# Graph network on one core: first layer fused by node block, edge tables reordered, ordering loop of 20 columns

### What does this kernel compute?

```python
h = relu(layernorm(x))
x = x + _L0(h)      # concat(h, mean of h[src] over the edges of each dst) @ W + b
h = relu(layernorm(x))
x = x + _L1(h)      # relational convolution, twice: 4 bases, 8 relations, edge norm, self loop
h = relu(layernorm(x))
x = x + _L2(h)      # MACE-like interaction: edge MLP of 4 layers, tensor product, segment sum
h = relu(layernorm(x))
x = x + _L3(h)      # mish(concat(h[src], h[dst], attr) @ W1 + b1), mish(. @ W2 + b2), segment sum, node MLP
```

### Which lines change?

`normalize` can take statistics made earlier, run other work on TensorE first, and leave the transposed h as two bf16 halves. The stages `neighbor_mean`, `transpose_nodes` and `node_stage` of the first layer become one block, `layer0`, that goes block by block: mean, transposition, product, add, statistics for the next norm. Its weights, and the first weight of the next layer, are loaded during the first norm; its product is made of three bf16 products for one of float32. The statistics of the later norms are made by the layer ahead of each. `edge_tables` makes all source products first, then the destination ones; eight gathers, the first attribute and destination loads and the clearing of `total` are issued in it. The ordering loop has 20 columns per pass in place of 4 (PE, ACT and DVE alike; DVE shown). What `EdgeGathers` and `ConvLoad` hold is what `edge_mlp_pass` and `ConvRoom` held before.

```diff
+STRIDE = 20
...
-            with dve.Fori(0, EC // 4) as i:
-                for s in range(4):
-                    j = 4 * i + s
+            with dve.Fori(0, EC // STRIDE) as i:
+                for n in range(STRIDE):
+                    s = n % 4
+                    j = STRIDE * i + n
...
-def normalize(pg, tag, columns=None, sp_work=None, pool_work=None, room=None):
...
+def normalize(pg, tag, columns=None, sp_work=None, pool_work=None, pe_work=None, halves=False, room=None, stats=None):
...
+            if given:
+                dve.sem_inc(chain, 1)
+            else:
+                for b in range(NB):
+                    last = nc.vector.bn_stats(out=stats[:, b, :], in_=pg.x[:, b, :])
+                last.then_inc(chain, 1)
             dve.wait_ge(chain, 1)
...
-            if room is None:
+            if not halves:
                 for b in range(NB):
                     dve.wait_ge(turned, b + 1)
                     nc.vector.tensor_copy(pg.hT[:, :, nodes_of(b)], ps[b % 2][:, :, 0:BN]).then_inc(taken, 1)
             else:
-                conv_weight_low(pg, room, dve, 0)
+                if room is not None:
+                    conv_weight_low(pg, room, dve, 0)
                 for b in range(NB):
                     dve.wait_ge(high_made, b + 1)
                     nc.vector.tensor_tensor(hT_parts(pg)[:, 1, :, nodes_of(b)], ps[b % 2][:, :, 0:BN],
...
+            if room is not None:
+                conv_weight_high(pg, room, act, 0)
             act.wait_ge(var, 1)
             nc.scalar.sqrt(sd[:, :], sd[:, :]).then_inc(root, 1)
             act.wait_ge(scaled, 1)
             for b in range(NB):
                 nc.scalar.activation(pg.h[:, b, :], pg.x[:, b, :], ACT.Relu, bias=nmr[:, b:b + 1],
                                      scale=rs[:, b:b + 1]).then_inc(normed, 1)
-            if room is not None:
-                conv_weight_high(pg, room, act, 0)
+            if halves:
                 for b in range(NB):
...
+            if pe_work is not None:
+                pe_work(pe)
             for b in range(NB):
                 pe.wait_ge(normed, b + 1)
...
+def layer0(pg, conv, stats):
...
+        def load(sp):
+            for n in range(2):
+                sp.dma_start(w[:, 4 * n:4 * n + 4, :], weight_rows(pg.inp["L0_gnn_W"][n * D:(n + 1) * D, :]))\
+                    .then_inc(w_in, 16)
+            sp.dma_start(bias[:, :], row_on_all(pg.inp["L0_gnn_b"], BN)).then_inc(bias_in, 16)
+            load_conv_weight(pg, conv, sp, 0)
+
+        def counts(pe):
+            for b in range(NB):
+                accumulate(nc, count_ps[:, b:b + 1], [(pair_columns(pg, sb, COEFS, b), pg.ones[0:BN, 0:1])
+                                                      for sb in range(NB)]).then_inc(counted, 1)
+
+        normalize(pg, "n0", sp_work=load, pe_work=counts, halves=True)
+        hT, words = hT_parts(pg), w[:, :, :].bitcast(BF16)
+        w_high, w_low = words[..., 1::2], words[..., 0::2]
+        @block.tensor
+            def mean(b):
+                if b >= 2:
+                    pe.wait_ge(scaled, b - 1)
+                accumulate(nc, mean_ps[b % 2][:, :], [(pair_columns(pg, sb, COEFS, b), pg.h[:, sb, :])
+                                                      for sb in range(NB)]).then_inc(made, 1)
+
+            def product(b):
+                if b >= 2:
+                    pe.wait_ge(added, b - 1)
+                parts = [(hT[:, 0, f, nodes_of(b)], hT[:, 1, f, nodes_of(b)], f) for f in range(4)]
+                parts += [(totalT[:, 0, f, :], totalT[:, 1, f, :], 4 + f) for f in range(4)]
+                for n, (high_a, low_a, f) in enumerate(parts):
+                    if b == 0:
+                        pe.wait_ge(split, n // 4 + 1)
+                    if n == 4:
+                        pe.wait_ge(low, b + 1)
+                    for m, (lhsT, rhs) in enumerate(three_products(high_a, low_a, w_high[:, f, :], w_low[:, f, :])):
+                        last = nc.tensor.matmul(out_ps[b % 2][0:BN, :], lhsT, rhs, start=(n == 0 and m == 0),
+                                                stop=(n == 7 and m == 2))
+                last.then_inc(out_made, 1)
+
+            mean(0)
+            for b in range(NB):
+                if b + 1 < NB:
+                    mean(b + 1)
+                pe.wait_ge(scaled, b + 1)
+                if b >= 2:
+                    pe.wait_ge(low, b - 1)
+                for f in range(4):
+                    last = nc.tensor.transpose(turn_ps[b % 2][:, f, 0:BN], total[:, f * P:(f + 1) * P],
+                                               pg.ident[0:BN, 0:BN])
+                last.then_inc(turned, 1)
+                product(b)
+        @block.scalar
+        def _(act):
+            for b in range(NB):
+                act.wait_ge(turned, b + 1)
+                if b >= 1:
+                    act.wait_ge(out_made, b)
+                nc.scalar.copy(totalT[:, 0, :, :], turn_ps[b % 2][:, :, 0:BN]).then_inc(high, 1)
+
+        @block.gpsimd
+        def _(pool):
+            pool.wait_ge(bias_in, 16)
+            for b in range(NB):
+                nc.gpsimd.tensor_tensor(pg.x[:, b, :], pg.x[:, b, :], bias[:, :], ALU.add).then_inc(biased, 1)
+
...
+            def split_weight(n):
+                at = slice(4 * n, 4 * n + 4)
+                dve.wait_ge(w_in, 16 * 2)
+                nc.vector.tensor_tensor(w_low[:, at, :], w[:, at, :], w_high[:, at, :], ALU.subtract).then_inc(split, 1)
+
+            def scale(b):
+                dve.wait_ge(made, b + 1)
+                if b >= 1:
+                    dve.wait_ge(turned, b)
+                nc.vector.tensor_scalar(total[:, :], mean_ps[b % 2][0:BN, :], share[:, b:b + 1], None,
+                                        ALU.mult).then_inc(scaled, 1)
+
+            def total_low(b):
+                dve.wait_ge(high, b + 1)
+                nc.vector.tensor_tensor(totalT[:, 1, :, :], turn_ps[b % 2][:, :, 0:BN],
+                                        totalT[:, 0, :, :], ALU.subtract).then_inc(low, 1)
+
+            def add(b):
+                dve.wait_ge(out_made, b + 1)
+                dve.wait_ge(biased, b + 1)
+                nc.vector.tensor_tensor(pg.x[:, b, :], pg.x[:, b, :], out_ps[b % 2][0:BN, :], ALU.add).then_inc(added, 1)
+                dve.wait_ge(added, b + 1)
+                nc.vector.bn_stats(out=stats[:, b, :], in_=pg.x[:, b, :])
+
+            dve.wait_ge(counted, NB)
+            link(nc.vector.tensor_scalar(count[:, :], count_ps[0:BN, 0:NB], 1.0, None, ALU.max))
+            link(nc.vector.reciprocal(share[:, :], count[:, :]))
+            split_weight(0)
+            scale(0)
+            split_weight(1)
+            for b in range(NB):
+                total_low(b)
+                if b + 1 < NB:
+                    scale(b + 1)
+                if b >= 1:
+                    add(b - 1)
+                if b < BASES:
+                    split_pairs(pg, b)
+            add(NB - 1)
+
+
...
-                    nc.vector.tensor_tensor(pg.x[:, b, :], pg.x[:, b, :], bias, ALU.add)
+                    link(nc.vector.tensor_tensor(pg.x[:, b, :], pg.x[:, b, :], bias, ALU.add))
+                    nc.vector.bn_stats(out=stats[:, b, :], in_=pg.x[:, b, :])
...
+        conv = ConvLoad(pg, ctx)
+        layer0(pg, conv, pg.x_stats)
+        room = ConvRoom(pg, ctx, conv)
+        normalize(pg, "n1", halves=True, room=room, stats=pg.x_stats)
         for c in range(CONVS):
-            relation_conv(pg, c, room)
+            relation_conv(pg, c, room, pg.x_stats)
...
-            nc.gpsimd.memset(total[:, :, :], 0.0).then_inc(cleared, 1)
-            for g in range(RING):
-                gather_rows(g, g)
+            for g in range(2, RING):
+                gathers.rows(pg, pool, g, g)
                 for k in range(TG):
-                    gather(g, g, k)
+                    gathers.gather(pg, table_src, g, k)
...
+                dve.wait_ge(read, b + 1)
+                nc.vector.bn_stats(out=pg.x_stats[:, b, :], in_=pg.x[:, b, :])
...
             for b in range(NB):
                 if b >= 2:
                     pe.wait_ge(src_taken, b - 1)
-                    pe.wait_ge(to_taken, b - 1)
                 accumulate(nc, src_ps[b % 2][0:BN, :], [(pg.hT[:, f, nodes_of(b)], later.big[:, 0, f, :])
                                                         for f in range(4)]).then_inc(src_made, 1)
+            for b in range(NB):
+                if b >= 2:
+                    pe.wait_ge(to_taken, b - 1)
                 accumulate(nc, dst_ps[b % 2][0:BN, :], [(pg.hT[:, f, nodes_of(b)], later.big[:, 1, f, :])
                                                         for f in range(4)]).then_inc(to_made, 1)
 
         @block.scalar
         def _(act):
             nc.scalar.copy(w_attr[:, :], later.attr[:, :]).then_inc(w_high, 1)
-            for f in range(4):
-                nc.scalar.copy(w2[:, 0, f, :], later.big[:, 2, f, :]).then_inc(w_high, 1)
```

(136 more changed lines are left out.)

104 lines of the change are left out of this document (33 added, 71 removed).

### Where does the old version spend its time?

One profiled execution on the slowest core, in us unless ns is written; L12 is line 12 of the kernel. 1 busy time (PEld: TensorE's weight loads), 2 busy tenths in 40 slices (PEclk: granted clock), 3 DMA queues, 4 the chain that ended last, 5 costly groups with the idle time before them and its releaser, 6 DMA issues. The chain is left out here.

```text
span 2512.3 us, 39290 instructions
## 1 busy us (share of the span) xinstructions
PE 2112.3 (84%) x11339; PEld 1125.0 (45%) x11339; DVE 1843.1 (73%) x3713; ACT 1463.1 (58%) x2268; POOL 1226.8 (49%) x1051
## 2 busy tenths in 40 slices
PE   0668278877798995899999998699999999999975
PEld 0334156653465553344444444245555544555432
DVE  8669988882333334799999986289999999999823
ACT  2559689950211222344444443399999999999822
POOL 0671066630376001533333320378888888888630
PEclk9768699988899997899999999899999999999988
DMA  3310010001222422533333330433222222222000
GB/s 135 127 26 6 0 51 0 0 0 38 72 70 62 129 83 80 165 105 91 97 86 102 87 68 10 124 85 93 71 80 75 74 75 71 76 74 79 22 0 21
DMA packets 81532, 170.15 MB, mean 68 GB/s; under 512 B 17362, under 2 KB 43205, under 8 KB 80433
## 3 DMA queue, kind: packets, MB, share of 16 engines
q0 software_dynamic: 35840, 98.88, 14.4%
q1 hardware_dynamic: 45608, 70.25, 8.3%
HBM read 144.93 MB, written 23.98 MB: 67 GB/s over the span
## 5 line engine op out<-in xcount | busy, mean ns | idle before, releaser
L805 PE MATMUL e_two_ps<-w,e_first 128*128 128x512 bf16 x1408 | 421.1, 381 | 0.0
L524 POOL DMA_INDIRECT sorted_records<-edge_record,slot_row x160 | 209.4, 1309 | 189.9 <-POOLq L649 126.0
L805 PE MATMUL e_two_ps<-w,e_first_low 128*128 128x512 bf16 x704 | 267.6, 380 | 0.0
L1591 POOL TENSOR_TENSOR e_first_low<-e_first 128x1024 bf16<-128x1024 f32 x88 | 248.5, 2823 | 18.8 <-DVE e_first L1782 18.8
L1596 POOL TENSOR_TENSOR e_msg_low<-e_act 128x1024 bf16<-128x1024 f32 x88 | 227.7, 2588 | 59.9 <-DVE e_act L1794 59.2
L566 PE MATMUL pairs_ps<-cell_high,src_hot 128*128 128x144 bf16 x1180 | 166.2, 227 | 88.8 <-POOL cell_rest L584 52.1
L1408 ACT ACTIVATE u_msg<-u_t,slot_record 128x128 f32<-128x128 f32 x528 | 172.9, 391 | 101.2 <-DVE u_t L1447 93.0
L1583 POOL DMA_INDIRECT e_got<-src_table,e_idx x176 | 186.4, 1059 | 70.4 <-issue 35.3
L1327 POOL DMA_INDIRECT u_got<-up_table,u_idx x176 | 168.4, 957 | 76.6 <-issue 41.8
L1373 PE MATMUL u_sum_ps<-u_msg,u_hot 128*125 128x512 f32 x352 | 189.6, 620 | 15.8 <-DVE u_msg L1464 14.9
L805 PEld LDWEIGHTS e_two_ps<-w,e_first 128*128 128x128 bf16 x1408 | 134.8, 98 | 149.1 <-issue 3.5
(11 more groups left out here) (330 smaller groups left out, 5326.6 us busy)
## 6 DMA issues: line engine op xcount, KB each, us to landing
conv_w<-in_L_gnn_basis_dram SPq DMA_DIRECT2D x8, 1024.0 KB
sorted_records<-pairs SPq DMA_DIRECT2D x5, 1408.0 KB, 10.9
edge_record<-in_edge_floats_dram SPq DMA_DIRECT2D x2, 3125.0 KB
later_w<-in_L_gnn_W_dram SPq DMA_DIRECT2D x6, 1024.0 KB
attr_parts<-h SPq DMA_DIRECT2D x22, 256.0 KB, 2.1
e_attrT<-attr_parts SPq DMA_DIRECT2D x44, 128.0 KB
e_dst_all<-dst_row SPq DMA_DIRECT2D x44, 125.0 KB
pairs<-in_edge_floats_dram SPq DMA_DIRECT2D x1, 3125.0 KB
```

What stands on the lines that cost most here:

```text
L524: pg.nc.gpsimd.indirect_dma_start(out=pg.sorted, out_offset=bass.IndirectOffsetOnAxis(ap=pg.slot_row[:, j:j + 1], axis=0), in_=pg.edge_rec ...
L805: last = nc.tensor.matmul(out, lhsT, rhs, start=(n == 0), stop=(n == len(pairs) - 1))
L1591: nc.gpsimd.tensor_tensor(first_low[:, r % 2, 2 * u:2 * u + 2, :], full, upper(full), ALU.subtract).then_inc(low1, 1)
```

### How fast was the old version?

| what | value |
|---|---|
| time, median of 3 (lowest, highest) | 2508.04 us (2507.97, 2512.88) |
| the profiled execution: its own time, its span | 2514.05 us, 2512.3 us |
| busy: PE, DVE, ACT, POOL | 2112.3, 1843.1, 1463.1, 1226.8 us |
| mean granted TensorE clock | 0.929 |
| first norm, its own block | 539.7 to 551 us: statistics 3.07 us, PE transposes 4.82 us from 545.06 |
| second norm, its own block | 642.1 to 660 us |
| 60 bf16 products of 512 columns in the relational layer | 13.11 us |
| barrier that opens the pass over the edges | 1591.1 us |
| its first indirect gather; the first four | 1594.27 us; one each 1.26 us, landing 3.7 us after issue |

### What was expected?

TensorE was taken to set the pace in the first layer, with gaps at barriers and behind a load. Gains of 28 + 5 + 5 + 12 + 4 = 54 us gave 2454 us, between 2438 and 2474.

### Faster or slower?

The kernel now needs 2.2% less time.

| | before | after |
|---|---|---|
| time, median of 5 (lowest, highest) | 2511.91 us (2507.97, 2513.19) | 2454.93 us (2452.58, 2458.11) |
| ratio, 95% interval | | 0.9781 [0.9771, 0.9792] |
| the profiled execution: its own time, its span | 2514.05, 2512.3 us | 2452.58, 2450.8 us |
| mean granted TensorE clock | 0.929 | 0.938 |

What follows compares the result with a forecast made beforehand.

Steps and rivals of the forecast that it cites:

- the first layer: First layer with the norm ahead of it: block of about 54 us for 90 us, norm about 8 us longer; gain 28 us.
- Early load or fusion: First layer: the 11.2 us wait for the load goes, as do two barriers.
- The layer's block: First layer's block: 24.1 us means, about 3 transpositions, 26 products, some 3 at either end; about 54 us.
- Cheaper products: First layer: 120 bf16 products at 0.22 us each take 26 us in place of 34 us in float32.
- The norm grows by 8 us: First norm: the counts (9.9 us) ahead of its transpositions and the two-step halves delay its end by about 8 us.
- Second norm: Second norm: loses its 3.1 us of statistics and the wait for its weight, 5 us of 18.
- The third and fourth norms: The other two norms: lose 3 us each, less one block's statistics; 5 us together.
- Tables: Last layer's seam: eight gathers landed at the barrier, only a one-hot and a copy remain before the pass; gain 12 us.
- Ordering loop: Ordering loop beside the scatters: at 1.49 us a column, 7 more columns worth 6 us; 4 us taken.
- The weight halves, read with a stride of two: First layer's products: a term that could fail; reading the weight halves at half rate would cost 26 us.
- The longer loop body: Ordering loop, strongest way to a slower kernel: 79 columns lose 0.77 us each, 61 us, giving 2519 us; slower had 0.03.
- the gain of the loop: Ordering loop: a term that could fail; its gain, taken as 4 us, may be nil.

### Why was the prediction right?

The forecast was a gain of 54 us; the medians give 57 us, the pair of profiles 61.5 us. The main cause is the first layer, half of the gain. With the norm ahead of it, which took over the counts, it went from 102.4 to 73.8 us, 28.6 us less; the forecast was 28 us. Cut at the same instructions, the two traces put the 28.6 us here:

- 13.6 us: in the kernel before, 15.7 us passed between the end of the means and the first product (transpositions, a barrier, and a load issued only then, 11.2 us of waiting). In the fused block TensorE has no such gap; only the 2.1 us of transpositions are left.
- 10.4 us: the products, 37.5 us in the kernel before and 27.1 us after. Of this 7.4 us is three bf16 products in place of one in float32, and 3.0 us is the clock: behind the gap the first 8 instructions took 6.5 us in place of 3.4.
- 3.6 us: the counts, 9.8 us gone from the layer, for a norm 6.2 us longer.
- 1.0 us: the end of the block.

Point by point:

- Early load or fusion. The forecast struck the 11.2 us wait from the sum and did not say which part of the change removes it. With the loads put back to the start of the layer's block, norm and layer took only 2.8 to 4.3 us more, because 10 us of means now run while the load is under way. In this order fusion hides most of the load, and issuing it early adds the rest.
- The layer's block, 54 us forecast, 55.4 measured. The forecast's own parts do not add up to 54: 24.1 us of means, 3 us of transpositions and 26 us of products are 53, and "some 3 us at either end" makes 59. Measured were 24.1, 2.1, 27.1 and 1.9 us at the end, with nothing at the start. So 54 was near by luck: the ends that its own words ask for were not counted, and they turned out small.
- Cheaper products: 26 us in place of 34. They take 27.1 us after, and took 37.5 before; the 3 us of lower clock ahead were in the 90 us that the forecast started from, but not in its 34. With float32 products the layer's block was 6.3 us longer but the norm, freed of making two halves, 2 to 3 us shorter, so this part is worth 3 to 5 us there, a small share of the 28.6.
- The norm grows by 8 us. It grew by 6.2. With the counts alone put back into the layer's block the norm was 14.7 us, and norm and layer lost 7.1 to 8.6 us together. Counting put in idle time of TensorE costs little even ahead of the transpositions: this term was too pessimistic by 2 us, and the layer's block too optimistic by 1, so that the 28 for both came out.
- Second norm: 5 us forecast, 5.6 measured. The third and fourth norms: 5 forecast together, 2.5 + 2.6 measured. The added statistics do lengthen VectorE's last blocks in the layer ahead; the relational stretch grew by 0.7 us, and by 0.3 in the repeat of the changed kernel.
- Tables: 12 us forecast, 10.2 measured. With the eight early gathers put back into the pass, 9.3 us of it was lost. What the forecast left behind the barrier, a one-hot and a copy of about 3 us, was right (2.6 us). What it missed is that the barrier came 2.7 us later, counted from the start of the tables: the source products started on the lower clock and lost 1.4 us (18.7 us for 40 instructions, 17.3 us for the 40 of the destination), and the barrier opened 3.5 us behind the last product in place of 2.4. With the gathers put back it was 2.4 again.
- Ordering loop: 4 us forecast, of the 6 us that one column for each scatter, 1.49 us, would give. In the first pair of profiles exactly those 7 more columns were done beside the scatters, 73 in 109 us, and the loop ended 6.0 us earlier. On another chip the loop of 20 columns made 61 columns in that time, 1.78 us each, and the loop of 4 made 57; it left 5 columns more to do and cost 4.3 us. The gain is there, but one column for each scatter is not what longer passes always give, and how they help beside the scatters is not shown.

The three things that could have gone the other way did not. The weight halves, read with a stride of two, did not halve the rate, which would have cost 26 us. From start to start of two products of 512 columns it is 0.226 us (median over the layer), beside 0.216 us in the relational layer, where the operand is dense. That is 5% more and about 1 us in all; whether the stride makes it is not shown. The Trainium skill, page "SBUF — State Buffer", section "Door 1: The DMA port swizzle", says that SBUF has lines of 16 bytes and that consecutive accesses keep full bandwidth while at least two fall in a line. A stride of 4 bytes puts four in a line, and the trace agrees but for the 5%. The longer loop body was fetched no slower: the second phase ran at 0.88 us per column with 4 and with 20. And the gain of the loop was not nil.

Two things were in no term of the sum. The first block of the third layer took 14.6 us in place of 17.7, and the edge pass and tail 3.7 us less; nothing in them was changed. Neither looks like the chance of one execution, though the kernel before has only one profile. The first took 14.5 to 14.7 us in the repeat of the changed kernel and in four of the five profiles of its other forms (below), the second was 2.1 to 3.8 us shorter in all of them. In the first 100 us of the pass the granted clock was 0.91 before and 0.96 after and in the repeat; what moved the clock was not tested.

So the terms of the forecast, 54 us, measure 55.5 us in the pair of profiles (28.6 + 5.6 + 5.1 + 10.2 + 6.0), with the tables too high by 2 and the loop too low by 2, and about 6 us more lie where the forecast had nothing. That the forecast time, 2454 us, is met within 1 us is luck besides: it starts from 2508.0 us, and the median before was 2511.9 us.

What was not tried: undoing the fusion itself, with the means of all blocks first and the products behind them, and with it the early load without the fusion. That the gap between means and products closed by fusion is read from the traces and from the run with the loads put back; whether the early load alone would have closed as much of it is open.

### What carries over to other kernels?

A load that an engine waits for at a stage's start can be hidden in two ways, by issuing it a stage earlier or by letting work that doesn't need it stand ahead in the same stage; here the second alone hid most of it, the first alone was not tried, and the two don't add up: with the second in place the first was worth 3 to 4 us, not 11. A term taken away (counts, a product's cost) is worth what its neighbours don't take up: price a moved piece by the stretch that gives it up and the stretch that takes it in together. In a long kernel an effect of 3 us is shown by the stretch it acts in, cut at the same instructions in both traces, not by the end-to-end time, which moved by 10 us from chip to chip for the same program; in the profiles the ordering loop alone ended 11 us later.

### What did the runs show of the hardware?

The clock's rise is not tied to one place. In the third norm and the block behind it the same instructions follow an idle stretch of TensorE of much the same length (9.6 us before, 9.7 after, 9.0 with float32 products in the first layer), yet the granted clock rose at different points. The windows of the first 3 us of that block (columns as in the ordering loop's windows; the clock is the third number from the end), for the kernel before, the one after, and the one with float32 products in the first layer:

```profile
979.40:983.00 3.60, 3.56 (x17) 3.59 (x18) 0.69 (x1) 0.00 (x0) 0.00 (x0) 0.50 0.00 0
```

```profile
937.40:940.00 2.60, 2.60 (x22) 2.50 (x23) 1.30 (x2) 0.00 (x0) 0.00 (x0) 1.00 0.00 2
```

```profile
958.30:961.50 3.20, 3.15 (x15) 3.18 (x16) 0.69 (x1) 0.00 (x0) 0.00 (x0) 0.50 0.02 5
```

At 1.2 GHz (0.50) the block's 40 instructions take 6 us and more, at 2.4 GHz (1.00) under 5; the block with its table was 17.7 us in two of these and 14.6 us in one. The other five profiles of changed forms are like the one after: under 5 us for the instructions, 14.5 to 14.7 us for the block. So the 3 us mostly come with the changed kernel, as far as one profile of the kernel before can show. But the float32 run has the shortened norm too, so the shortening alone doesn't decide it; why the clock rises during the transpositions in six of the profiles and 3 us later in the two others stays open.

Beside GpSimd's indirect scatters the ordering loop falls into step with them: a scatter starts every 1.49 us, and for long stretches one column is made in each. It isn't the clock: where GpSimd pauses, the columns come at full speed while the clock is still low. Windows of the kernel before; GpSimd's busy time is the last of the five:

```profile
134.00:136.00 2.00, 1.17 (x5) 0.59 (x5) 1.74 (x5) 1.49 (x6) 1.70 (x2) 0.50 0.10 23
136.00:138.00 2.00, 1.93 (x9) 0.97 (x10) 1.74 (x10) 1.51 (x6) 0.01 (x1) 0.50 0.11 21
138.00:142.00 4.00, 3.80 (x25) 2.25 (x23) 4.00 (x21) 4.00 (x15) 2.56 (x3) 0.75 0.05 10
```

VectorE makes 5 instructions in the first 2 us, beside the scatters, and 10 in the next 2 us without them, both at clock 0.50. In the third window the scatters are back and VectorE still makes 21 in 4 us, so they do not always hold it up. Two rows from the timeline of the first window:

```profile
134.83 1.18 POOL L524 DMA_INDIRECT sorted_records<-edge_record,slot_row  x1 [0.30 <-issue]
...
135.17 0.84 DVE L477 TENSOR_SCALAR pair_key_hot<-iota_lane,pair_lane,key_part 125x128 f16<-125x128 bf16 x2
```

The pair of instructions takes 0.53 us where no scatter runs, and here 0.84 us, and it ends with the scatter, at 136.01. In this trace 54 of the 72 scatters between 88 and 197 us end within 0.02 us of the end of a VectorE instruction; after the change it is 53, and 44 and 27 in the repeat and in the loop of 4 columns on the other chip. The Trainium skill, page "SBUF — State Buffer", section "Who interferes with whom", says that VectorE in its two-port modes (`tensor_scalar` can enter them) and GpSimd exclude each other for a whole instruction, whichever comes first. The lock-step and the common ends fit that, but no run here takes the modes away, and why it lets go for some microseconds isn't explained.
